# Interleaving the four partial sums that GpSimd hands to VectorE

### What is the reference?

```python
def _cin_forward(x, ws, bs):
    b, m, D = x.shape                      # 1024, 39, 16
    prev = x
    logit = []
    for k in range(len(ws)):
        h = prev.shape[1]                  # 39, then 128, 128
        z = jnp.einsum('bmd,bhd->bdmh', x, prev).reshape(b, D, m * h)
        t = jnp.einsum('bdc,co->bdo', z, ws[k]) + bs[k]
        t = jnp.transpose(t, (0, 2, 1))
        norm = jnp.sqrt(jnp.sum(t * t, axis=(-2, -1), keepdims=True))
        t = t / norm
        logit.append(t)
        prev = t
    return jnp.sum(jnp.concatenate(logit, axis=1), axis=-1)
```

### What was edited?

GpSimd's last addition of a pair reads the two running sums in the same order as before, field by field and 128 units in each, but stores unit o of field t at position 4o + t instead of 128t + o. VectorE's reduction takes its four values of a unit from four neighbouring positions instead of four that are 128 apart. The number of elements, the operations, the waits and their places in the order are as they were.

```diff
+            def by_fields(ap):
+                return ap.rearrange("p (t o) -> p t o", t=GROUP)
+
             def merge(i, v):
+
                 pair = i * PAIRS + v
                 pool.wait_ge(adds, (pair + 1) * ADDS)
                 wait(pool, total_ready[POOL], pair - 1)
-                nc.gpsimd.tensor_tensor(merged[:, pair % 2, :], wide[:, 0, :], wide[:, 1, :], ALU.add
+                nc.gpsimd.tensor_tensor(merged[:, pair % 2, :].rearrange("p (o t) -> p t o", t=GROUP), by_fields(wide[:, 0, :]),
+                                        by_fields(wide[:, 1, :]), ALU.add
                                         ).then_inc(merged_ready, 1)
...
                 dve.wait_ge(merged_ready, pair + 1)
                 wait(dve, turned, pair)
-                nc.vector.tensor_reduce(total[POOL][:], merged[:, pair % 2, :].rearrange("p (t o) -> p o t", t=GROUP),
+                nc.vector.tensor_reduce(total[POOL][:], merged[:, pair % 2, :].rearrange("p (o t) -> p o t", t=GROUP),
                                         AX.X, ALU.add).then_inc(total_ready[POOL], 1)
```

### What does the profiler show before the change?

The page is one execution under the profiler, slowest core; times in us unless marked ns, Lnnn a source line. Parts: engine busy times, 40 slices in busy tenths (PEclk is TensorE's granted clock), DMA queues, the critical chain, the costliest instruction groups (busy, mean ns, idle before and its releaser), DMA issues. The chain is left out here.

```text
span 2041.0 us, 35234 instructions
## 1 busy us (share of the span) xinstructions
PE 1981.2 (97%) x8576; PEld 1558.3 (76%) x8576; DVE 1779.1 (87%) x6001; ACT 1562.2 (77%) x5388; POOL 1721.6 (84%) x1441
## 2 busy tenths in 40 slices
PE   3999999999999999999999999999999999999997
PEld 2777777777777777777777777777777777777776
DVE  4988988889888889888898888898888998888998
ACT  3777777777777777777777777787777777777776
POOL 1989888898888888888888888888888988888876
PEclk9999999999999999999999999999999999999999
DMA  7100111101111101111011111011110111110100
GB/s 192 37 20 23 39 40 40 37 5 39 39 40 37 24 19 40 39 40 37 5 38 39 40 37 28 15 40 39 40 37 10 33 39 40 38 33 10 40 2 2
DMA packets 52288, 71.13 MB, mean 35 GB/s; under 512 B 16353, under 2 KB 22098, under 8 KB 52082
## 3 DMA queue, kind: packets, MB, share of 16 engines
q1 hardware_dynamic: 52082, 68.89, 14.2%
HBM read 67.30 MB, written 1.57 MB: 34 GB/s over the span
## 5 line engine op out<-in xcount | busy, mean ns | idle before, releaser
L332 ACT ACTIVATE products<-inner,xrow 128x128 f32<-128x128 f32 x4992 | 1422.9, 375 | 411.0 <-PE inner L609 389.0
L488 DVE SCALAR_TENSOR_TENSOR part<-inner,xrow,part 128x128 f32<-128x128 f32 x4608 | 1302.0, 339 | 177.5 <-PE inner L609 167.0
L607 PE MATMUL inner<-wh,ph 128*128 128x512 f32 (+1 forms) x2560 | 1099.4, 429 | 21.3 <-DVE part L488 15.4
L245 POOL TENSOR_TENSOR wide<-wide,products 128x512 f32<-128x512 f32 (+1 forms) x768 | 947.4, 1250 | 112.6 <-ACT products L332 104.9
L608 PE MATMUL inner<-wl,ph 128*128 128x512 f32 (+1 forms) x2560 | 989.8, 387 | 0.0
L609 PE MATMUL inner<-wh,pl 128*128 128x512 f32 (+1 forms) x2560 | 989.0, 386 | 0.0
L607 PEld LDWEIGHTS inner<-wh,ph 128*128 128x128 f32 x2560 | 481.4, 188 | 173.9 <-DVE part L488 72.3
L608 PEld LDWEIGHTS inner<-wl,ph 128*128 128x128 f32 x2560 | 482.4, 188 | 127.5 <-issue 52.2
L609 PEld LDWEIGHTS inner<-wh,pl 128*128 128x128 f32 x2560 | 480.8, 188 | 93.5
L245 POOL TENSOR_TENSOR wide<-products 128x512 f32<-128x512 f32 x256 | 328.3, 1299 | 146.5 <-ACT products L332 144.2
L232 POOL TENSOR_TENSOR x<-x,xa 117x512 f32<-117x512 f32 (+1 forms) x220 | 282.8, 1305 | 41.2 <-DMA x<-x 41.2
(11 more groups left out here) (33 smaller groups left out, 531.8 us busy)
## 6 DMA issues: line engine op xcount, KB each, us to landing
x<-x SPq DMA_DIRECT2D x64, 546.0 KB
x<-x SPq DMA_DIRECT2D x32, 468.0 KB
xa<-x SPq DMA_DIRECT2D x32, 234.0 KB
ws<-w SPq DMA_DIRECT2D x8, 512.0 KB, 15.1
xrow<-xr SPq DMA_DIRECT2D x32, 78.0 KB, 1.8
out<-outb SPq DMA_DIRECT2D x96, 16.0 KB, 1.4
ws<-w SPq DMA_DIRECT2D x2, 448.0 KB, 14.7
w0s<-w0a SPq DMA_DIRECT2D x1, 351.0 KB
```

The source lines that it names most:

```text
L245: nc.gpsimd.tensor_tensor(sum_, before, products[:, (pair * GROUPS + g) % PRODUCT_SLOTS, cols], ALU.add).then_inc(adds, 1)
L332: ins = nc.scalar.activation(products[:, num % PRODUCT_SLOTS, cols], inner[POOL][num % ACT_SLOTS][:, cols], ACT.Copy, scale=xrow[i % 2][:, ...
L488: ins = nc.vector.scalar_tensor_tensor(to, source, scalar, sum_, ALU.mult, ALU.add)
L607: nc.tensor.matmul(to, ph[k][:, rows], high, start=True, stop=False)
```

### What were the times without the change?

| | before |
|---|---|
| median of 3 runs | 2043.25 us (2042.4 to 2043.42) |
| the profiled execution | 2042.84 us, span 2041.0 us |
| TensorE matmuls busy | 1981.2 us (97%) |
| VectorE busy | 1779.1 us (87%) |
| GpSimd busy | 1721.6 us (84%) |
| ScalarE busy | 1562.2 us (77%) |
| granted TensorE clock, mean | 0.996 |

### Did it help?

Faster: a run takes 0.62% less time than it did.

The kernel with the new layout took 2030.28 us (2029.91 to 2030.97) against 2043.32 us for the kernel before in the same comparison: 13.0 us less, a ratio of 0.9938 with a 95% interval of 0.9925 to 0.9951. The forecast was 2034 us, between 2028 and 2043.

The account below looks back on a forecast made before the run. TensorE, busy 97% of the span, was taken to bound the kernel. Of at most 12 us from 31 shorter reductions, 9 to 10 were taken, plus 0.4 us at the end: 2034 us, range 2028 to 2043.

Parts of the forecast that it names:

- Only one reduction in four counts: Only the VectorE reduction ahead of TensorE's wait counts, in 31 tiles: 31 x 0.39 = 12 us at most.
- A discount for losses on the way: Of 12 us, 9 to 10 remain: VectorE may reach TensorE's or ScalarE's results earlier, or the norm chain comes late.
- The new length of the reduction: VectorE's merging reduction, without its stride, falls from 1.092 to about 0.70 us: 0.39 us saved, 128 times.
- The last reduction at the kernel's end: The last reduction lies on the closing chain and gives 0.4 us.
- GpSimd's strided write: GpSimd's 1.291 us addition, unpriced with strided stores, has 1.27 us to spare; up to a doubling costs the steady state little.
- The danger that the forecast named: GpSimd's write takes 3.3 us, the reduction waits 0.7 us every pair: about 2062 us; slower by over 0.2%: 0.12.
- The standstill: TensorE waits 31 times, nearly once a tile, for a bank VectorE has not read out: 15.4 us in all.

### Why was the prediction right, and where its sum was off?

**Main cause.** TensorE sets the pace of this kernel (97% busy), and once in each of 31 of the 32 tiles it stood still because VectorE, at the end of 16 us of work without a break, had not yet read out a bank. The shorter reduction gave 0.413 us back in that run of work. 31 x 0.413 = 12.8 us is what the steady state gained, and the kernel went from 2043.32 to 2030.28 us. With the new layout only in the pair whose reduction stands in that run, the kernel took 2029.74 us; with it in the other three pairs and not in that one, 2043.32 us. The other 96 reductions were worth nothing that these times resolve, though they took 40 us off VectorE's busy time.

**Only one reduction in four counts: right.** The forecast said so from the timeline, where the wait follows one of the four reductions and VectorE has no idle time between. The two half-changes of the paragraph above show it: a quarter of the saved busy time brought all of the gain, three quarters of it brought none.

**A discount for losses on the way: this term was mis-sized.** The forecast worked out 12 us and took 9 to 10 of them, for the case that VectorE would run into results of TensorE, ScalarE or the norm chain earlier. Nothing was lost. In the kernel before, VectorE's rows show idle time at 1020.01 us and next at 1044.31 us, with the reduction at 1031.04 us and TensorE's wait ending at 1036.75 us between them; in the kernel after, at 1015.12 and next at 1039.02 us. VectorE was behind with its work in the whole stretch and stayed so after the cut, so it waited for nobody, and all of the 0.413 us passed through. The timeline before the change had this already.

**The new length of the reduction: nearly right.** The forecast took 0.70 us, a little over the 0.679 us of a contiguous reduction with a quarter of the outputs. It came out at 0.679 us, so 128 outputs instead of 32 cost nothing that the trace shows. The saving was 0.413 us and not 0.39, which is worth 31 x 0.023 = 0.7 us. The undone discount of 2 to 3 us and these 0.7 us are most of the 3.7 us between 2034 and 2030.28 us.

**The last reduction at the kernel's end: right.** The forecast gave it 0.4 us. From the start of the last merging reduction to the end of the kernel it was 8.7 us before and 8.4 us after. With 12.8 us from the steady state this makes 13.1 us, and 13.0 us were measured.

**GpSimd's strided write: it had no price in the rows, and it was nearly free.** The addition went from 1291 to 1304 ns. `merged` was still ready some 1.26 us before VectorE read it. The danger that the forecast named, an addition of 3.3 us that makes VectorE wait in each pair, didn't come. Its sum also used the margin of another pair than the one that counts: for the reduction at 1031.04 us `merged` was ready at 1028.47 us (the addition started at 1027.19 us and took 1.28 us), so 2.57 us were to spare there and not 1.27 us. With the new write and the old read the kernel adds up the wrong values and serves only for its time: it took 2042.81 us, a ratio of 0.9998 [0.9989, 1.0007]: the write neither costs nor gives.

**The standstill was larger than its row, and part of it is left.** The forecast read the wait as 15.4 us for 31 tiles, the idle time listed ahead of the matmuls. The starts of the matmuls tell more: in steady work one starts every 0.23 us, though each is listed with 0.39 us, so the list hides the first part of a delay. At this bank the first two matmuls started 0.77 us late a tile in the kernel before and 0.35 us late in the kernel after. The forecast's sum didn't suffer, since the 0.413 us cut is less than either figure for the wait. But the change has not reached the bottom: with the old layout, and VectorE's column sum of 0.68 us moved behind the wait, the kernel took 2026.18 us, 17.1 us less than before, or 0.57 us a tile in the steady state. At least 0.16 us a tile more than the change gave can thus be had, and at most about 0.35 us; the two changes together were not tried.

The Trainium skill, page "Advanced Engine Details and Errata", section "SBUF Cachelines", states that accesses which go to a different 16-byte line each time pay a penalty, and accesses within one line don't. For VectorE's read the trace agrees: four values 512 bytes apart against four in one line, 1092 against 679 ns for 512 values. For GpSimd's write it shows almost nothing of the kind: 512 stores that are each 16 bytes from the last cost 13 ns more than 512 neighbouring ones. The runs don't tell whether this is because GpSimd, at 2.5 ns an element (1291 / 512), is slower than the penalty; other strides were not tried.

### What carries over to other kernels?

Where the bounding engine waits once in a period for a helper, look for the helper's unbroken run of work ahead of that wait: here what was cut from that run came back in full, and the same cut elsewhere was worth nothing. If the run has no idle row in the trace, that speaks against a discount on the saving. Measure the wait by the starts of the bounding engine's instructions, and not by its listed idle time alone: here 0.77 us against 0.49 us a tile. A stride can be moved from a reader that is in arrears to a writer that has time, and then the write must be priced by itself; here it cost 13 ns against 413 ns saved. And look for something that may be done later: moving a column sum of 0.68 us behind the wait gained 17.1 us, more than the 13.0 us of the faster reduction.

### What did the runs show of the hardware?

- VectorE's reduction of 128x512 float32 values in fours took 1091 to 1092 ns with the four 512 bytes apart and 679 ns with the four side by side, 0.81 ns less a value; the same 679 to 681 ns as a reduction in sixteens.
- GpSimd's addition of 128x512 float32 values took 1291 ns with neighbouring stores and 1304 to 1305 ns with stores 16 bytes apart. The forecast's slowest case had 3.3 us.
- TensorE's matmuls of 512 columns are listed with 0.39 us each and start every 0.23 us in steady work, so a delay below 0.16 us (0.39 - 0.23) between two of them leaves no idle time in the list, and a longer one too little. A wait of 0.51 us of the weight load left no bracket at its matmul, yet this one started 0.48 us after the one ahead of it; 0.91 us left a bracket of 0.49 us and a start 0.87 us after. The matmul behind such a wait is listed with 0.50 us, and the next starts 0.33 to 0.34 us after it, 0.1 us late.
